# Attention with a quantized feed-forward part: scores by single banks, scale products in one operation, one store on another queue, new orders

**Trace summary.** One profiled execution on the slowest core, in us unless ns is written; L12 is line 12 of the kernel. 1 busy time (PEld: TensorE's weight loads), 2 busy tenths in 40 slices (PEclk: granted clock), 3 DMA queues, 4 the chain that ended last, 5 costly groups with the idle time before them and its releaser, 6 DMA issues.

```text
span 61.7 us, 1872 instructions; the slowest of 8 cores (60.3 to 61.7 us)
## 1 busy us (share of the span) xinstructions
PE 50.4 (82%) x647; PEld 30.8 (50%) x647; DVE 46.7 (76%) x150; ACT 37.5 (61%) x72; POOL 43.0 (70%) x110
## 2 busy tenths in 40 slices
PE   2999999999959398678699779879989999999200
PEld 0333579998645247446344343344436666657000
DVE  4354289899889999899989899959985974474700
ACT  2994095558544142524976691999898984994100
POOL 4797103539999949909999999073999669399900
PEclk9999999999999999999999999999999999999999
DMA  0595920000000000000000000000000000000051
GB/s 0 206 253 106 285 76 0 0 0 5 5 0 11 0 0 0 0 0 0 5 0 11 0 0 0 0 11 0 0 0 0 11 0 0 0 11 0 0 128 43
DMA packets 2264, 1.79 MB, mean 29 GB/s; under 512 B 1232, under 2 KB 1872, under 8 KB 2256
## 3 DMA queue, kind: packets, MB, share of 16 engines
q1 hardware_dynamic: 2112, 1.49, 10.2%
q10 hardware_dynamic: 144, 0.20, 0.9%
HBM read 1.43 MB, written 0.26 MB: 27 GB/s over the span
## 4 chain that ended last, share of the span: by engine, by line
POOL 39%; PE 29%; issue 10%; DVE 9%; ACT 5%; DVEq 1%; POOLq 0%; ACTq 0%
PE ps L938 9%; PE ps L1115 8%; POOL scaled L577 7%; POOL products L611 7%; POOL summed L586 5%; POOL quantized L596 5%; PE ps L1094 4%; POOL xc L556 3%; POOL raised L437 2%; POOL split L448 2%; PE ps L1042 2%; ACT probs L718 2%; POOL split L565 2%; DVE stats L771 2%; POOL tabs L547 2%
## 5 line engine op out<-in xcount | busy, mean ns | idle before, releaser
L847 DVE TENSOR_REDUCE block_max<-ps 128x2 f32<-128x512 f32 (+1 forms) x40 | 23.7, 634 | 2.2 <-PE ps L1042 1.9
L718 ACT ACTIVATE probs<-ps,exp_scale 128x1024 f32<-128x1024 f32 (+1 forms) x20 | 19.9, 1032 | 3.0 <-PE ps L1094 3.0
L1115 PE MATMUL ps<-probs,v_sb 128*17 128x128 f32 (+1 forms) x216 | 10.9, 311 | 0.0
L1042 PE MATMUL ps<-qk 48*128 48x256 f16 (+1 forms) x80 | 7.4, 260 | 1.2 <-DVE block_max L847 0.8
L1094 PE MATMUL ps<-qk 50*128 50x128 f16 (+1 forms) x108 | 7.4, 234 | 0.5 <-ACT probs L718 0.4
L577 POOL TENSOR_SCALAR scaled<-xc,qinv 128x128 f32<-128x128 f32 x16 | 5.7, 374 | 2.5 <-DVE qinv L907 2.5
L586 POOL TENSOR_TENSOR summed<-scaled,raised 128x256 f32<-128x256 f32 (+1 forms) x9 | 6.1, 698 | 1.4 <-DVE raised L437 1.1
L938 PE MATMUL ps<-zeros_bf 128*128 128x512 bf16 x13 | 5.7, 629 | 1.2 <-DVE zeros_bf L738 1.2
L596 POOL TENSOR_TENSOR quantized<-summed,raised 128x256 bf16<-128x256 f32 (+1 forms) x9 | 6.1, 700 | 0.2
L611 POOL TENSOR_SCALAR products<-unit_rows,unit_scale,rstd 128x64 f32<-128x64 f32 x16 | 6.0, 400 | 0.0
L1115 PEld LDWEIGHTS ps<-probs,v_sb 128*17 128x17 f32 x216 | 4.5, 96 | 2.5 <-issue 0.7
(11 more groups left out here) (135 smaller groups left out, 104.5 us busy)
## 6 DMA issues: line engine op xcount, KB each, us to landing
xs<-x SPq DMA_DIRECT2D x3, 256.0 KB, 5.8
xs<-x SPq DMA_DIRECT2D x2, 128.0 KB, 2.9
weights<-wqkv ACTq DMA_DIRECT2D x1, 192.0 KB, 3.1
out<-out_sb SPq DMA_DIRECT2D x3, 64.0 KB, 1.7
table_sb<-table SPq DMA_DIRECT2D x1, 112.0 KB, 5.8
w_sb<-wffn SPq DMA_DIRECT2D x1, 64.0 KB, 5.5
out<-out_sb SPq DMA_DIRECT2D x2, 32.0 KB, 1.6
```

Source lines behind the costliest of these rows:

```text
L718: nc.scalar.activation(probs[:, k % PR, :, 0:w].rearrange("p (g b) n -> p b g n", b=PAIR_HEADS), ps[:, low:high + 1:high - low, 0:PAIR_HEA ...
L847: nc.vector.tensor_reduce(block_max[:, i, bank_heads(b), u], words(e, PAIR_HEADS * n * P).rearrange("p (h n) -> p h n", h=PAIR_HEADS), axi ...
L1042: ins = nc.tensor.matmul(banks[b][:, g * w:(g + 1) * w], qk[rows, i // CT, 1, g, q0:q0 + P], qk[rows, u, 0, g, 0:w], start=not has_diagona ...
L1115: ins = nc.tensor.matmul(ps[32 * h:32 * h + VC, O_BANK, at:at + n * P], v_sb[:, j + m, h, :], probs[:, k % PR, h, m * n * P:(m + 1) * n * ...
```

**Starting point.**

| what | value |
|---|---|
| time, median of 3 runs | 63.56 us (63.16 to 64.33) |
| time of the profiled execution | 63.45 us |
| its span, slowest core | 61.7 us (cores 60.3 to 61.7) |
| PE / PEld busy | 50.4 us (82%) / 30.8 us (50%) |
| DVE busy | 46.7 us (76%) |
| ACT busy | 37.5 us (61%) |
| POOL busy | 43.0 us (70%) |

**Reference program.**

```python
# x: (2, 1024, 256); 16 heads of 16 dims (4 plain, 12 rotated); latent 64
def reference(x, Wq, Wkv_down, Wk_up, Wv_up, ffn_weight):
    xn = layernorm(x)                       # eps 1e-5, no weights
    q = heads(xn @ Wq)
    c_kv = xn @ Wkv_down
    k, v = heads(c_kv @ Wk_up), heads(c_kv @ Wv_up)
    q, k = rope(q), rope(k)                 # on the last 12 dims of a head
    scores = q @ k.T / 4, causal mask
    attn = softmax(scores) @ v
    # fp8 e4m3 rounding by blocks of 128 of a row, scale = max|block| / 448
    ffn = quant_dequant(xn) @ quant_dequant(ffn_weight).T
    return x + attn + ffn
```

**Modification.**

- A scores step names one bank (s.tile.chunk.bank) instead of two. It waits for that bank alone, fills it with the matmuls of one half of the rows, and its reduction waits for that bank alone.
- The 16 multiplications for the scales' products become four with both operands spread (L611), after a small multiplication `rs` of the unit scales with the rows' factors. The scaling of the quantization (L577) becomes an operation of two inputs for two blocks each.
- The store of stage 0 goes out on ScalarE's queue; the other four stay on SyncE's, in the order 1, 2, 3, 4.
- Small head operations are placed ahead of the scores of later tiles in the orders (on VectorE `val.3`, `scale.1` and `unfit` now come before the scores of tile 4). The sum, the low half and the raising of part 3, and output 3, go to GpSimd; the centring of chunk 2, the second half of chunk 3 and an eviction of sums go to ScalarE.
- 8 warm matmuls instead of 13, and no hot ones. All orders are new.

```diff
@@ -124,34 +124,35 @@
 
 
 PE_STEPS = """
-    warm.9 warm.2 warm.2 xt.0 bound fold norm xt.1 A.0 xt.2 xt.3 A.1 A.2 turn.0 A.3 s.0.0 s.1.0 turn.1 hot.7.b
-    s.3.0 s.2.1 hot.2.b s.3.1 hot.5.t s.2.0 turn.2 hot.3.t turn.3 s.4.0 shift.0 unit wt s.5.2 t.0.0 t.0.1
-    shift.1 s.4.1 t.1.0 s.4.2 pv.0.0 s.5.0 t.1.1 pv.0.1 t.1.2 s.5.1 pv.1.0 xdt.0 ot.0 t.1.3 s.6.3 pv.1.1 shift.2
-    s.6.1 pv.1.2 t.2.2 s.6.0 pv.1.3 t.2.0 ffn.0 t.2.3 s.7.2 xdt.1 t.2.1 pv.2.0 s.6.2 t.2.4 pv.2.2 pv.2.1 s.7.0
-    t.2.5 pv.2.3 shift.3 pv.2.4 t.3.2 s.7.3 t.3.0 pv.2.5 s.7.1 t.3.1 t.3.3 pv.3.0 xdt.2 ot.1 pv.3.2 pv.3.1
-    shift.4 pv.3.3 t.4.0 ot.2 ot.3 t.4.1 ffn.1 t.4.2 pv.4.0 xdt.3 t.4.3 ffn.2 ffn.3 pv.4.1 pv.4.2 pv.4.3 ot.4"""
+    warm.8 xt.0 bound fold norm xt.1 A.0 xt.3 xt.2 A.1 A.2 turn.0 A.3 s.0.0.0 s.1.0.0 s.0.0.1 s.1.0.1 turn.1
+    s.3.0.0 s.3.0.1 s.2.1.0 s.2.1.1 s.3.1.0 s.3.1.1 s.2.0.0 turn.2 s.2.0.1 turn.3 shift.0 s.4.0.0 s.4.0.1 t.0.0
+    wt unit s.5.2.1 shift.1 s.5.2.0 t.0.1 s.4.1.0 s.4.1.1 pv.0.0 s.4.2.1 s.4.2.0 t.1.0 s.5.0.0 t.1.1 s.5.1.0
+    s.5.0.1 pv.0.1 s.5.1.1 t.1.2 pv.1.0 xdt.0 t.1.3 ot.0 s.6.3.1 s.6.3.0 shift.2 pv.1.1 s.6.1.0 s.6.1.1 t.2.2
+    s.6.0.0 pv.1.2 pv.1.3 s.6.0.1 t.2.0 ffn.0 t.2.3 s.7.2.0 s.7.2.1 xdt.1 pv.2.0 s.6.2.0 t.2.1 s.6.2.1 t.2.4
+    s.7.0.0 s.7.0.1 t.2.5 pv.2.2 pv.2.3 pv.2.1 shift.3 pv.2.4 t.3.2 s.7.3.0 s.7.3.1 s.7.1.0 t.3.0 pv.2.5 t.3.1
+    s.7.1.1 t.3.3 xdt.2 pv.3.0 pv.3.2 pv.3.1 shift.4 ot.1 pv.3.3 t.4.0 ot.3 ot.2 ffn.1 t.4.1 t.4.2 pv.4.0 ffn.2
+    xdt.3 t.4.3 pv.4.1 ffn.3 pv.4.2 pv.4.3 ot.4"""
 ACT_STEPS = """
-    early rowmean upsquares root.0 bound inverse.0 squares xt.0 fold xt.1 root.1 inverse.1 xt.2 hi.0 xt.3 dup.0
-    val.2 turn.0 hi.1 abs.w abs.0 turn.1 hi.3 dup.2 hi.2 turn.2 turn.3 shift.0 t.0.0 shift.1 t.0.1 abs.1 t.1.0
-    oev.0 t.1.1 xdt.0 t.1.2 t.1.3 shift.2 abs.2 t.2.2 oev.1 t.2.0 t.2.3 t.2.1 xdt.1 t.2.4 t.2.5 shift.3 abs.3
-    t.3.2 t.3.0 oev.2 t.3.1 t.3.3 shift.4 t.4.0 t.4.1 t.4.2 t.4.3 oev.4"""
+    early rowmean upsquares root.0 inverse.0 bound squares xt.0 fold xt.1 root.1 inverse.1 xt.3 xt.2 hi.0 dup.0
+    xc.2 val.2 turn.0 hi.1 turn.1 abs.0 hi.3 hi.2 dup.2 abs.w dup.3 turn.2 shift.0 t.0.0 turn.3 shift.1 t.0.1
+    abs.1 t.1.0 oev.0 t.1.1 t.1.2 xdt.0 t.1.3 shift.2 abs.2 t.2.2 oev.1 t.2.0 t.2.3 xdt.1 t.2.1 t.2.4 t.2.5
+    shift.3 abs.3 t.3.2 t.3.0 oev.2 t.3.1 t.3.3 store.0 shift.4 oev.3 t.4.0 t.4.1 t.4.2 t.4.3 oev.4"""
 DVE_STEPS = """
-    set stats.0 stats.1 center aggr.0 aggr.1 stats.2 stats.3 square.0 cube.0 amax.0 aggr.2 scale.0 power rstd.0
-    aggr.3 fit stats.4 scales.0 stats.5 stats.6 aggr.4 stats.7 aggr.5 aggr.6 aggr.7 amax.w prod.0 square.1
-    value.0 cube.1 rstd.1 sum.0 scales.1 amax.1 qinv.0 prod.1 val.0 scale.w val.1 value.1 qinv.w prod.2 sum.1
-    value.2 prod.3 s.0.0.0 value.3 s.0.0.1 s.1.0.0 s.1.0.1 sum.3 max.0 high.0 s.3.0.0 low.0 s.3.0.1 s.2.1.0
-    s.2.1.1 lo.3 s.3.1.0 s.3.1.1 s.2.0.0 s.2.0.1 max.1 high.1 low.1 s.4.0.0 s.4.0.1 unit scale.1 qinv.1 unfit
-    val.3 wt s.5.2.1 s.5.2.0 amax.2 s.4.1.0 s.4.1.1 s.4.2.0 s.4.2.1 s.5.0.0 s.5.0.1 s.5.1.0 s.5.1.1 max.2 high.2
-    low.2 scale.2 inv.0 ot.0 qinv.2 s.6.3.1 s.6.3.0 amax.3 s.6.1.0 s.6.1.1 s.6.0.0 s.6.0.1 ffn.0 s.7.2.0 s.7.2.1
-    out.0 scale.3 qinv.3 s.6.2.0 s.6.2.1 max.3 high.3 low.3 s.7.0.0 s.7.0.1 s.7.3.0 s.7.3.1 s.7.1.0 s.7.1.1
-    raise.3 max.4 high.4 low.4 xdt.2 oev.3 inv.1 ot.1 ffn.1 inv.2 ot.2 inv.3 ot.3 xdt.3 ffn.2 ffn.3 out.2 inv.4
-    ot.4 out.3 out.4"""
+    set stats.0 stats.1 center aggr.0 aggr.1 square.0 cube.0 amax.0 stats.2 stats.3 aggr.2 power rstd.0 stats.4
+    aggr.3 fit stats.5 aggr.4 scales.0 scale.0 stats.6 stats.7 aggr.5 aggr.6 aggr.7 amax.w prod.0 square.1
+    value.0 cube.1 rstd.1 sum.0 scales.1 scale.w val.1 amax.1 prod.1 val.0 value.1 qinv.w prod.2 sum.1 qinv.0
+    value.2 prod.3 s.0.0.0 value.3 s.0.0.1 s.1.0.0 s.1.0.1 max.0 high.0 s.3.0.0 low.0 s.3.0.1 s.2.1.0 s.2.1.1
+    s.3.1.0 s.2.0.0 s.3.1.1 s.2.0.1 val.3 max.1 scale.1 high.1 unfit low.1 s.4.0.0 s.4.0.1 wt unit qinv.1 amax.2
+    s.5.2.1 s.5.2.0 s.4.1.0 s.4.1.1 s.4.2.1 s.4.2.0 s.5.0.0 s.5.1.0 s.5.0.1 s.5.1.1 max.2 scale.2 high.2 low.2
+    qinv.2 inv.0 ot.0 s.6.3.1 s.6.3.0 amax.3 s.6.1.0 s.6.0.0 s.6.1.1 s.6.0.1 ffn.0 s.7.2.0 s.7.2.1 s.6.2.0
+    s.6.2.1 scale.3 qinv.3 max.3 out.0 high.3 low.3 s.7.0.1 s.7.0.0 s.7.3.0 s.7.3.1 s.7.1.0 s.7.1.1 max.4 high.4
+    low.4 xdt.2 inv.1 ot.1 inv.3 inv.2 ot.3 ffn.1 ot.2 ffn.2 xdt.3 ffn.3 out.2 inv.4 ot.4 out.4"""
 POOL_STEPS = """
-    xc.0 tab.0 xc.1 tab.1 lo.0 tab.2 tab.3 vq.0 vq.w lo.1 dup.1 xc.2 raise.0 add.0 sum.2 lo.2 dup.3 raise.w
-    add.w xc.3 round.w units vq.1 sxw.0 round.0 sxw.1 raise.1 add.1 round.1 vq.2 join.0 raise.2 vq.3 sxw.2 add.2
-    round.2 add.3 round.3 join.1 sxw.3 join.2 join.3 out.1"""
-
-OUT_STEPS = "out.2 out.0 out.1 out.3 out.4"
+    xc.0 xc.1 tab.0 rs.0 tab.1 lo.0 tab.2 tab.3 lo.1 dup.1 vq.0 vq.w sum.2 sum.3 units lo.2 raise.w lo.3 add.w
+    round.w raise.0 sxw.0 add.0 vq.1 round.0 xc.3 raise.1 vq.2 add.1 raise.2 round.1 rs.2 join.0 vq.3 add.2 rs.1
+    round.2 raise.3 sxw.1 sxw.2 add.3 round.3 join.1 rs.3 out.1 sxw.3 join.2 join.3 out.3"""
+
+OUT_STEPS = "out.1 out.2 out.3 out.4"
 
 
 def steps(text):
@@ -172,7 +173,7 @@
 
 
     small_kinds = ("wt", "unit", "shift", "ot", "xdt", "ffn")
-    unit_at = banks_of(pe_steps, ("s", *small_kinds), ("s",))
+    unit_at = banks_of(pe_steps, ("s", *small_kinds), ())
     tbank_at = banks_of(pe_steps, ("fold", "bound", "xt", "turn", "t"), ("t",))
 
     act_drains = count(act_steps, "fold", "xt", "turn", "t", *small_kinds)
...
@@ -447,6 +451,22 @@
             eng.wait_ge(high_ready[c], 1)
             tensor_tensor(low_units(c), rot[:, c, :, :, :], high_units(c), ALU.subtract).then_inc(low_ready[c], 1)
 
+        def scale_rows(eng, tensor_tensor, c):
+            eng.wait_ge(unit_ready, unit_scale_at[c] + 1)
+            eng.wait_ge(rstd_ready, group_of(c * CT) + 1)
+            tensor_tensor(row_scales[:, c, :, :], scales_of(unit_scale, c).rearrange("p (t a) -> p t a", a=EH),
+                          rstd[:, chunk_tiles(c)].unsqueeze(2).to_broadcast([P, CT, EH]), ALU.mult)\
+                .then_inc(row_scales_ready[c], 1)
+
+        def join_halves(eng, tensor_tensor, c):
+            halves = scaled_halves[:, ffn_at[c] % 2, :, :, :]
+            drained(eng, ("ffn", c))
+            tensor_tensor(base[:, chunk_tiles(c), :], halves[:, :, 0, :], halves[:, :, 1, :], ALU.add)\
+                .then_inc(halves_joined[c], 1)
+            eng.wait_ge(halves_joined[c], 1)
+            tensor_tensor(base[:, chunk_tiles(c), :], base[:, chunk_tiles(c), :], xs[:, chunk_tiles(c), 0:COLS],
+                          ALU.add).then_inc(base_ready[c], 1)
+
         def add_out(eng, tensor_tensor, s):
             i0, n = STAGES[s]
             drained(eng, ("ot", s))
@@ -454,6 +474,11 @@
                 eng.wait_ge(base_ready[c], 1)
             tensor_tensor(out_sb[:, i0:i0 + n, :], base[:, i0:i0 + n, :], attn[:, i0:i0 + n, :], ALU.add)\
                 .then_inc(out_ready[s], 1)
+
+        def store(eng, s):
+            eng.wait_ge(out_ready[s], 1)
+            eng.dma_start(out.rearrange("(t p) n -> p t n", p=P)[:, stage_slice(s), :], out_sb[:, stage_slice(s), :])\
+                .then_inc(out_stored, 16)
 
         def evict_fold(eng, copy, e):
             bank_full(eng, e)
@@ -500,10 +525,7 @@
             sp.dma_start(table_sb[:, :, :], table).then_inc(table_loaded, 16)
             sp.dma_start(w_sb[:, 0, :], wffn).then_inc(wf_loaded, 16)
             for s in out_order:
-                tiles = stage_slice(s)
-                sp.wait_ge(out_ready[s], 1)
-                sp.dma_start(out.rearrange("(t p) n -> p t n", p=P)[:, tiles, :], out_sb[:, tiles, :])\
-                    .then_inc(out_stored, 16)
+                store(sp, s)
             sp.wait_ge(out_stored, 16 * len(STAGES))
 
         @block.gpsimd
...
@@ -573,10 +595,12 @@
                     pool.wait_ge(qinv_ready, qinv_at[c] + 1)
                     if round_at[c] >= 2:
                         pool.wait_ge(rounded, round_at[c] - 1)
-                    for k in range(n):
-                        ins = nc.gpsimd.tensor_scalar(work_of(scaled, c)[:, k, :], src[:, k, :],
-                                                      scales_of(qinv, c)[:, k:k + 1], 1.0, ALU.mult, ALU.mult)
-                    ins.then_inc(scaled_ready, 1)
+                    for part in parts_of(n):
+                        each = scales_of(qinv, c)[:, part]
+                        ins = nc.gpsimd.tensor_tensor(work_of(scaled, c)[:, part, :], src[:, part, :],
+                                                      each.unsqueeze(2).to_broadcast([P, part.stop - part.start, P]),
+                                                      ALU.mult)
+                    ins.then_inc(scaled_ready[c], 1)
                 elif e[0] == "raise":
                     raise_magnitude(pool, nc.gpsimd.tensor_scalar, e[1])
                 elif e[0] == "add":
@@ -603,25 +627,17 @@
```

(123 more changed lines are left out.)

**After the run.** Faster: a run takes 2.8% less time than it did.

The changed kernel takes 61.87 us (median of 4 runs, 61.63 to 61.96) against 63.59 us before: a ratio of 0.9715, 95% interval 0.9661 to 0.9769. It is faster, by 1.7 us. Its profiled execution took 61.96 us, with a span of 60.1 us on the slowest core against 61.7 before.

A forecast was written before the change was run, and what follows sets the result against it. Bounds in turn: VectorE reducing scores, ScalarE's exponentials, then the queue of stores. The sum was 63.56 - 0.9 (end) - 0.6 (middle) - 0.3 (start) = 61.8 us, range 60.6 to 63.2.

The forecast's parts named there:

- net -0.6 us: Middle: shorter scale products and a lighter attention branch, less what TensorE's lost overlap and ScalarE's added work take back: -0.6 us.
- GpSimd's branch and the attention branch end together: Ahead of the last store: GpSimd's branch ends at 58.51 us, VectorE's at 58.72, so only moving both counts.
- the products of scales lose 3.1 us of busy time: On GpSimd: 16 operations of 0.40 us become four estimated at 0.73 us, 3.1 us less busy time.
- those waits: VectorE's score reductions no longer wait for both banks; 1.9 us of idle before them was put down to scores' matmuls.
- the lost overlap of the two halves: On TensorE: the two halves in each pair no longer overlap, taking back part of the middle's gain; no separate size.
- The way to the other side: TensorE's clock: without the removed warm and 17 filler matmuls single-bank scores stretch, 65.0 us; chance of slower 0.07.
- the 0.9 us of the forecast: End: store 0 on ScalarE's queue and store 1 first leave three issues of 0.47 us near the end: -0.9 us.
- -0.3 us: Start: five warm matmuls fewer are 2.2 us, but loads and statistics hold the first scores: -0.3 us.

**Why the prediction came out as it did.**

The forecast was 61.8 us, from 60.6 to 63.2, with faster as the likeliest outcome; measured were 61.87 us. The total fits, but two of its steps missed by more than 2 us each, in opposite directions: what the middle of the kernel gains, and what TensorE's clock takes back.

**The main cause: the two branches that end together both became shorter, which the sum had as "net -0.6 us" for the middle.** The prediction had seen that GpSimd's branch and the attention branch end together, and that the products of scales lose 3.1 us of busy time. It took most of that as lost, since only both branches together count. In fact both moved. With fillers (matmuls of zeros between the first scores) and 13 warm matmuls, which held TensorE's clock up, the changed kernel took 59.79 us, and on the slowest core its last addition ended at 55.94 us instead of 58.72: 2.8 us where 0.6 were forecast. That term is the step that failed.

**GpSimd's part of it are the products.** With them made by sixteen operations again, in the kernel with the clock held up, the fastest execution took 63.82 us, as much as the kernel before on that chip (63.7). GpSimd's last output started 3.55 us later, which is the whole difference of the products, 6.0 against 2.4 us. The chain of work that ended last tells the same: its share on GpSimd was 39% in the kernel before, 18% in the changed one with the clock held up, and 40% with sixteen operations again.

**The attention branch kept pace because of the order that single banks allow.** With pairs of banks in the same order, on cores that kept the clock at 1.0, the waits of the reductions for scores rose from 1.6 to 5.5 us and cores took about 62.5 us instead of 57.3. The prediction named those waits as a gain and the lost overlap of the two halves as a cost; the first was much larger. How single banks, the new order and the work that VectorE gave up (46.7 to 44.8 us busy) share the branch's gain, no run separates.

**The way to the other side did happen, and was outweighed.** The prediction named the loss of the fillers as the strongest danger, with 65.0 us, 3.2 more than its forecast, and gave slower 7%. The clock did fall: to half from about 21 to 34 us, after TensorE had been busy 1.01 of 2 us. In the kernel before, the 17 fillers alone were worth 3.1 us (66.71 us without them). In the changed kernel the fillers and 5 warm matmuls are worth 2.1 us (59.79 against 61.87), and the fillers with 8 warm matmuls 2.6 us in the one execution in which no core was late (59.31). The changed kernel shows it in the waits for TensorE, 3.6 us on VectorE's reductions and 4.7 us on ScalarE's exponentials, against 1.6 and 2.5 with the clock held up. The sum itself had no term for the clock. The page "TensorE: Matmul & The Clock Gate" of the Trainium skill says in its Part 1 that the array's default is half speed and that activity lifts it. The traces here agree: 0.5 granted after the thin stretch, and no fall from 19 to 33 us with the fillers in.

**The stores: mechanism right, and the 0.9 us of the forecast are two effects.** From the last addition to the end of the span it takes 1.9 us instead of 3.0, which is 1.1 us gained. With the old order of stores on one queue, clock held up, the kernel took 60.42 us instead of 59.79 and that stretch 2.6 us instead of 2.0, so the queue is worth 0.6 us of it. The rest came from the order of the additions: in the trace of before the last issue came 1.0 us after its data, since output 4 was ready 1.0 us after output 2, for which all stores waited. In the new order output 4 comes 1.4 us after output 2 (56.20 and 54.82 us), so a queue of five holds it up by less.

**The start: right in direction, half of its size, and held by something else.** Forecast were -0.3 us, as the loads and statistics were to hold the first scores. But the warm matmuls held them: the first reduction of scores started at 15.6 us in the median of eight cores with 8 of them, at 16.5 with 13 in the same kernel, and at 16.6 in the kernel before. In time that is 0.5 us (62.38 us in the fastest execution with 13 against 61.87).

In all, from the kernel before to the changed one: 63.6 - 2.8 (middle) - 1.1 (end) - 0.5 (start) + 2.6 (clock) = 61.8 us, where the forecast had 0.6, 0.9, 0.3 and nothing. The terms are good to some tenths, as the start and the clock each rest on one execution and the chips differ by that much. The good number came from errors that cancel, not from a good sum.

**What to carry to other kernels.**

Where two branches end together, work out what each of them would do alone before a saving on one of them is written off: if a new order shortens the other branch in the same change, the saving can count in full, as it did here. Look whether an engine has a line without gaps up to the end; on such a line each operation counts, and four operations over spread operands (0.61 us each) replaced sixteen small ones (1.50 us for four). Matmuls of zeros in a stretch where TensorE waits aren't waste: take them out only with the row of the granted clock beside the time, and leave them in when an order gets better, as the best kernel here with all its executions alike was the changed one with fillers and 13 warm matmuls (59.67 to 59.88 us). They guard only their own stretch: with them at 18 to 24 us, a kernel made thinner later by pairs of banks still lost the clock at 28 to 33 us.

**What the runs showed of the hardware.**

- TensorE's clock is set on each core for itself, and the slowest core is the time. With 8 warm matmuls and fillers, core 3 stood at 0.50 in 8 to 12 us while six others of the same execution stood at 1.00 and were fast. An execution in which all cores kept their speed took 59.31 us; where one or two cores of eight were slow it was 61.94 to 62.15. With 13 warm matmuls and fillers no execution had such a core (59.67 to 59.88 us), for some 0.5 us; in the changed kernel without fillers none of the eight profiled cores had it with 8 either, so how often it comes is not known. The page "TensorE: Matmul & The Clock Gate" of the Trainium skill says in Part 1 that the point of the rise varies from run to run. The runs here agree: the slow cores were 3 and 7 in one execution, 2 in the next and 0 in the third.
- The row of the granted clock can miss a slow start. With fillers and 8 warm matmuls one core had 1.00 in its windows of 8 to 17 us while its projection matmuls took 2.77 us for eight, against 1.47 on another core of the same execution; warm matmuls of 512 columns started 0.43 us apart at a shown clock of 1.0, 1.2 columns per ns, where fillers of 256 columns later started 0.11 us apart, 2.3 per ns. Durations of equal matmuls tell it.
- On GpSimd a multiplication of 256 elements with both operands spread took 0.61 us, less than the addition of two full inputs of 256 elements, 0.73 us, from which it had been estimated.
- One store held up its queue for 0.40 to 0.47 us at its issue when five followed each other, whether 32 or 64 KB (2.40 us for all), and for 0.34 to 0.40 us where the issues stood apart.
